# Latent attention: keys, rope and query latent from one 96-column stationary tile

### What is the reference?

```
def _L1_attn_ref(h_t, W_DQ, b_DQ, ..., W_O, b_O):
    D_MODEL, N_HEADS, D_K, D_C, D_HR = (256, 8, 128, 32, 32)
    ...
    c_q = h_t @ W_DQ + b_DQ
    c_kv = h_t @ W_DKV + b_DKV
    q_c = (c_q @ W_UQ + b_UQ).reshape(b, s, N_HEADS, D_K).transpose(0, 2, 1, 3)
    k_c = (c_kv @ W_UK + b_UK).reshape(b, s, N_HEADS, D_K).transpose(0, 2, 1, 3)
    v_c = (c_kv @ W_UV + b_UV).reshape(b, s, N_HEADS, D_K).transpose(0, 2, 1, 3)
    q_r = (c_q @ W_QR + b_QR).reshape(b, s, N_HEADS, D_HR).transpose(0, 2, 1, 3)
    k_r = (h_t @ W_KR + b_KR)[:, None, :, :]
    ...
    scores = jnp.einsum('bhsd,bhtd->bhst', q, k) * scale
    attn = jax.nn.softmax(scores, axis=-1)
    o = jnp.einsum('bhst,bhtd->bhsd', attn, v_c)
    ...
    return o @ W_O + b_O
```

### What does the change do?

The two weight matrices are copied side by side into one tile of 96 columns, in a slot of the inject buffer that the scan has left: keys and rope in columns 0 to 63, the query latent in columns 64 to 95. GpSimd does this with two instructions after the scan. The latent products are then one for each token tile and chunk, four in all where there were eight, and they write partitions 0 to 95 of bank 3. ScalarE and VectorE both wait for the last of them.

```diff
@@ semaphores
-    cq_mm cq_saved kk_mm kk_saved ...
+    w_lat lat_mm cq_saved kk_saved ...
@@ -217,6 +217,7 @@
         gated_t = inject[:, 0, :]
+        w_lat = inject[:, 2, 0:2 * (QROW + LAT)].rearrange("p (c n) -> p c n", c=2)
         gated = inject[:, 1, :].rearrange("p (t c k) -> p t c k", t=T, c=CH)
@@ -438,6 +439,10 @@ GpSimd, behind buv_rep
+
+            pool.wait_ge(s["injected"], counted(STEPS - 1))
+            pool.tensor_scalar(w_lat[:, :, 0:QROW], w_kv, 1.0, 1.0, ALU.mult, ALU.mult).then_inc(s["w_lat"], 1)
+            pool.tensor_scalar(w_lat[:, :, QROW:QROW + LAT], w_dq, 1.0, 1.0, ALU.mult, ALU.mult).then_inc(s["w_lat"], 1)
@@ -684,8 +689,8 @@ ScalarE
-            act.wait_ge(s["cq_mm"], 1)
-            act.activation(cq[QROW:QROW + LAT, :], BK[1][QROW:QROW + LAT, 0:SEQ], ACT.Identity,
+            act.wait_ge(s["lat_mm"], 1)
+            act.activation(cq[QROW:QROW + LAT, :], BK[3][QROW:QROW + LAT, 0:SEQ], ACT.Identity,
                            bias=lcols[QROW:QROW + LAT, COLS["bdq"][0]:COLS["bdq"][0] + 1]).then_inc(s["cq_saved"], 1)
@@ -1091,15 +1096,13 @@ TensorE
             pe.wait_ge(s["bias_folded"], 1)
+            pe.wait_ge(s["w_lat"], 2)
             for t in range(T):
                 tile_turned(2, t)
                 for c in range(2):
 
-                    last_q = pe.matmul(BK[1][QROW:QROW + LAT, t * P:(t + 1) * P], w_dq[:, c, :], x_t[:, c, t * P:(t + 1) * P], start=c == 0, stop=c == 1)
-                    last = pe.matmul(BK[3][0:LAT + ROPE, t * P:(t + 1) * P], w_kv[:, c, :], x_t[:, c, t * P:(t + 1) * P], start=c == 0, stop=c == 1)
-                if t == T - 1:
-                    last_q.then_inc(s["cq_mm"], 1)
-                    last.then_inc(s["kk_mm"], 1)
+                    last = pe.matmul(BK[3][0:QROW + LAT, t * P:(t + 1) * P], w_lat[:, c, :], x_t[:, c, t * P:(t + 1) * P], start=c == 0, stop=c == 1)
+            last.then_inc(s["lat_mm"], 1)
@@ -1564,7 +1567,7 @@ VectorE
             turned(2)
-            dve.wait_ge(s["kk_mm"], 1)
+            dve.wait_ge(s["lat_mm"], 1)
             dve.wait_ge(s["kones"], 3)
             dve.tensor_scalar(kk[0:LAT + ROPE, :], BK[3][0:LAT + ROPE, 0:SEQ], col("bkv", 0, LAT + ROPE), None, ALU.add).then_inc(s["kk_saved"], 1)
```

More of the change, by code:

```diff
@@ L161 @@
     buv_rep fold_mm fold_saved bias_folded abs_done scale_step tern_step tern_ready head_consts kones
-    cq_mm cq_saved kk_mm kk_saved ckvn_mm ckvn_saved head_mm head_saved scored maxed max_scaled pexp rinv p_normed p_normed_pool p_turned
+    w_lat lat_mm cq_saved kk_saved ckvn_mm ckvn_saved head_mm head_saved scored maxed max_scaled pexp rinv p_normed p_normed_pool p_turned
     pt_act pt_dve pv_mm o_act o_dve out1_mm
```

### What does the profiler show before the change?

One profiled execution on the slowest core, in us unless ns is written; L12 is line 12 of the kernel. 1 busy time (PEld: TensorE's weight loads), 2 busy tenths in 40 slices (PEclk: granted clock), 3 DMA queues, 4 the chain that ended last, 5 costly groups with the idle time before them and its releaser, 6 DMA issues.

```text
span 229.2 us, 3436 instructions; the slowest of 8 cores (225.5 to 229.2 us)
## 1 busy us (share of the span) xinstructions
PE 201.8 (88%) x1258; PEld 152.9 (67%) x1258; DVE 160.0 (70%) x259; ACT 132.4 (58%) x312; POOL 111.7 (49%) x100
## 2 busy tenths in 40 slices
PE   7399937889789998999987998999999799999884
PEld 4275624779678887888876766767765577466551
DVE  3249699999699999999997759442596523762511
ACT  2066859669999979999960132213683113572341
POOL 1300008999999999999998033040000106340120
PEclk9679995899999999999999999997999979999999
DMA  5993699930020004000000000000000000000001
GB/s 103 299 334 132 40 321 298 355 133 3 0 71 24 1 0 140 1 0 3 0 0 3 1 0 0 3 0 0 0 0 3 0 0 0 1 3 0 4 0 46
DMA packets 2227, 13.31 MB, mean 58 GB/s; under 512 B 266, under 2 KB 674, under 8 KB 1826
## 3 DMA queue, kind: packets, MB, share of 16 engines
q1 hardware_dynamic: 2210, 13.09, 19.3%
HBM read 12.80 MB, written 0.29 MB: 57 GB/s over the span
## 4 chain that ended last, share of the span: by engine, by line
PE 54%; DVE 15%; ACT 15%; POOL 5%; issue 4%; DMA 4%; SPq 0%; DVEq 0%; ACTq 0%
PE ps L916 8%; PE ps L935 6%; ACT soft_region L621 4%; DMA inproj_sb<-inproj_dram 4%; DVE xc_region L1335 4%; PE ps L1118 3%; POOL ro_region L412 3%; PE ps L1140 3%; DVE state L1402 3%; PE ps L1262 3%; PE ps L1206 3%; ACT inject L548 2%; ACT b_region L621 2%; PE ps L1108 2%; PE ps L771 2%
## 5 line engine op out<-in xcount | busy, mean ns | idle before, releaser
L412 POOL TENSOR_TENSOR ro_region<-state,b_region 128x1024 f32<-128x1024 f32 x20 | 47.4, 2382 | 0.2 <-DVE state L1402 0.2
L916 PE MATMUL ps<-head_sb,inject 128*128 128x128 f32 x256 | 35.9, 285 | 6.9 <-ACT inject L548 2.7
L916 PEld LDWEIGHTS ps<-head_sb,inject 128*128 128x128 f32 x256 | 29.6, 146 | 13.2 <-issue 4.8
L1402 DVE TENSOR_TENSOR_SCAN state<-soft_region,ps 128x1024 f32<-128x1024 f32 x16 | 36.0, 2271 | 0.8 <-ACT soft_region L621 0.8
L621 ACT ACTIVATE soft_region<-delta_region,a_neg 128x255 f32<-128x255 f32 x84 | 35.3, 502 | 2.2 <-DVE soft_region L1341 2.2
L935 PE MATMUL ps<-head_sb,ro_region 128*128 128x128 f32 x256 | 33.3, 274 | 1.0 <-POOL ro_region L412 1.0
L445 POOL TENSOR_TENSOR rstd_sb<-var_sb,half_c 128x1 f32<-128x1 f32 x10 | 5.5, 554 | 56.3 <-DVE var_sb L1503 56.3
L935 PEld LDWEIGHTS ps<-head_sb,ro_region 128*128 128x128 f32 x256 | 28.5, 141 | 3.6 <-issue 2.3
L400 POOL TENSOR_SCALAR inject<-inproj_sb,bt 128x512 f32<-128x512 f32 x34 | 23.4, 706 | 0.0
L621 ACT ACTIVATE b_region<-delta_region,a_neg 128x255 f32<-128x255 f32 x44 | 18.8, 504 | 0.0
L548 ACT ACTIVATE inject<-inproj_sb,bt 128x512 f32<-128x512 f32 x28 | 18.6, 716 | 0.0
(11 more groups left out here) (252 smaller groups left out, 387.0 us busy)
## 6 DMA issues: line engine op xcount, KB each, us to landing
layers_sb<-layers_dram SPq DMA_DIRECT2D x1, 4072.0 KB, 23.0
context_sb<-context_dram SPq DMA_DIRECT2D x1, 2517.0 KB, 18.3
b_region<-c_scratch SPq DMA_DIRECT2D x2, 768.0 KB, 7.8
inproj_sb<-inproj_dram SPq DMA_DIRECT2D x1, 1024.0 KB, 8.8
b_region<-c_scratch SPq DMA_DIRECT2D x2, 512.0 KB, 5.9
proj_sb<-proj_dram SPq DMA_DIRECT2D x1, 896.0 KB, 11.3
b_region<-c_scratch SPq DMA_DIRECT2D x2, 256.0 KB, 5.0
rows<-rows_dram SPq DMA_DIRECT2D x1, 512.0 KB, 23.4
```

Of the source, the lines that this page charges most:

```text
L412: pool.tensor_tensor(chunks(readout[:, step % RO, :]), chunks(state[step % HBUF]), c_rows[:, n:n + 1, :].broadcast_to([P, CH, SEQ]), ALU.m ...
L916: last = pe.transpose(INJECT[step % 2][:, c * SEQ + t * P:c * SEQ + (t + 1) * P], inject[:, step % INJ, t * DIN + c * P:t * DIN + (c + 1) ...
L1402: dve.tensor_tensor_scan(state[step % HBUF][:, lo:hi][:, way], decay[step % DBUF][:, lo:hi][:, way], INJECT[step % 2][:, lo:hi][:, way], 0 ...
```

### How long did it take before?

| | us |
|---|---|
| time, median of 3 runs | 231.93 (230.46 to 232.15) |
| the profiled execution's own time | 230.97 |
| its span on the slowest core (core 4) | 229.2 |
| its spans on all cores | 225.5 to 229.2 |
| TensorE busy | 201.8 (88%) |
| VectorE busy | 160.0 (70%) |
| ScalarE busy | 132.4 (58%) |
| GpSimd busy | 111.7 (49%) |

### What did the forecast say?

The prediction took TensorE to bound the kernel where the change acts. It summed 1.4 us from the stage and 0.5 us from the clock to 1.9 us saved, for 230.0 us, range 228.3 to 231.7.

### What happened to the run time?

The kernel now needs 1.1% less time.

The changed kernel took 228.77 us (median of 4 runs, 228.20 to 229.18) where the kernel before took 231.75 (4 runs, 230.46 to 232.15). The ratio is 0.9888 with a 95% interval of 0.984 to 0.9936: faster by 1.1%, 2.6 us, with 1.5 to 3.7 inside the interval. Forecast were 230.0 us with 228.3 to 231.7, so the time lies inside the range. Compared a second time, with 13 executions against 29, the same change gave 0.9901 (0.9871 to 0.9931), 2.3 us. Medians are of all executions of a kernel, ratios and their intervals of those in the faster of the chip's two states alone, so a ratio need not be the quotient of the medians beside it.

A forecast was written before the change was run, and what follows sets the result against it.

The forecast's parts named there:

- The pace of a pass: Latent products: one 96-column tile, always in the same place, runs near a full tile's pace, four products in about 1.0 us.
- The copy of the query latent: ScalarE's 0.47 us copy out of PSUM, today half hidden, becomes bare before the heads, which start at about 154.0 us.
- The building of the tile: Two copies on idle GpSimd right after the scan, even at 0.7 us each, end in time and cost nothing.
- The clock: Behind the stage, half rate loses core 4 about 1.1 us; a denser stage may spare some cores, counted as 0.5 us.
- The way to the other side: TensorE's new 0.4 us gap before the heads draws half clock onto more cores, eating 3 us, for 233 us; slower 0.06.
- The stage's term: From the latent products to the heads: heads start 1.4 us sooner, 1.0 at today's pace, and all behind moves along.

### Why was the prediction right, and which of its terms were too small?

The main cause is shown. The four wide products start the heads of the latent attention 1.50 us sooner after the same event, on each of the eight cores (9.22 us before, 7.72 with the change), and TensorE's work from there on hangs on the heads: from the first head to the end a core takes nearly the same time in both kernels, apart from stretches at half rate (72.1 us before and 72.0 to 72.4 with the change, on the cores with one such stretch). The change measured 0.9888 of the time before (0.984 to 0.9936), and 0.9901 (0.9871 to 0.9931) when measured again with more runs: 2.3 to 2.6 us. The forecast was 230.0 us, 1.9 below the kernel before, and 228.77 lies in its range of 228.3 to 231.7; but the likelier outcome was put within 1% (0.56, against 0.38 for more), and the ratio of 0.9888 is just beyond it.

**The pace of a pass: right, with its reason.** The prediction held that one tile that stays in its place would run near the pace of a full tile, four products in about 1.0 us for the 2.79 us of eight. They took 1.01. That the change of tile is what cost was tested without merging anything: with the eight products of before sorted by tile, 16 passes took 0.99 + 1.02 = 2.01 us in place of 2.79, and the heads started 0.78 us sooner. Seven changes of tile became one, so a change costs about 0.78 / 6 = 0.13 us here. In the alternating order the weight loads idle for 0.17 to 0.21 us ahead of each product, in the sorted one only where the tile changes. The Trainium skill has a rule for this in TensorEngine Tiling (Array Packing), Key Properties: changing the tiling mode, not only the tile, drains TensorE; a 128x32 and a 128x64 tile are two modes there. This trace agrees, with the 0.17 or 0.18 us of a pass in the alternating order and 0.12 to 0.13 in the sorted one. The two tiles also differ in their place and PSUM bank, and no run separates these.

**The gain in two halves.** Sorting gives 0.78 us of the 1.50. The other 0.72 is merging: it takes a further 2.01 - 1.01 = 1.00 us of products away and gives 0.28 back, since the query latent's copy of 0.47 us is no longer covered by the key products. In time the two are not told apart: sorting alone measured 0.9949 (0.9918 to 0.9979), and its interval overlaps that of the whole change.

**The copy of the query latent: right.** The prediction read it as half hidden before, where the trace has it wholly behind TensorE's work. It set it bare on the chain of the changed kernel and had the heads at about 154.0 us for products that begin at 152.32, 1.7 us behind their start. The chain has the copy in it, and the heads start 154.97 - 153.30 = 1.67 us behind the first weight load. The forecast saving of 1.4 us was 1.50.

**The building of the tile: right, priced too high.** It was put at up to 0.7 us for each copy on GpSimd; they took 0.30 and 0.24 us, with 5.22 us of idle time behind. With only these copies added to the kernel before, the ratio was 0.999 (0.9958 to 1.0022).

**The clock: a term that fits, but is not shown.** The prediction read a fall to 0.54 on the slowest core behind this stage, put its loss at about 1.1 us from one stretch of 2.4 us, and counted 0.5 us as gain because some cores would be spared. A fall costs more than that: the same 16 passes of the scores take 5.34 us on a core that falls and 3.65 on one that does not, 1.69 us. The stretch showed only part of the fall. How often cores fall at the scores differs from kernel to kernel. In two traces of eight cores with the eight products as they were, 3 of 16 cores fell. In three traces with the new stage (two of the changed kernel, one with TensorE's wait before the heads filled) 0 of 24 did. With the eight products sorted by tile it was 0 of 8, and with sixteen fillers (full-width products on constants) in front of heads that start later still, 0 of 8. But with every wide product made twice, 4 of 8 fell, the mean granted clock went down from 0.9626 to 0.9579, and the time went back to that of before (ratio 1.0006) though the heads were 0.62 us earlier. So what stands in front of the heads can cost clock behind them. That the change itself spares falls is weak: 3 of 16 against 0 of 24 may be chance, and the sorted order had none either.

How much of the time this makes is open. The falls at the scores that are gone would be 3 / 16 x 1.69 = 0.3 us on the mean core. They are not the only ones: a further stretch at half rate that begins 27 to 30 us behind the first head, worth about 1.7 us too, struck 10 of the 16 cores with the products as they were and 15 of the 24 with the new stage, so there the change spared nothing. The interval of the repeated comparison, 1.6 to 3.0 us, leaves 0.1 to 1.5 us above the stage's 1.50. The mean span of a core went down by 2.07 us. The mean granted clock rose by 0.0012, which is 0.0012 x 226 = 0.3 us of full-rate work, with a standard error as large as that. The prediction's 0.5 us fits into this; that it was this and not the chance of which executions were compared is argued, not shown, and as far as the traces go its size was luck.

The Trainium skill, in TensorE: Matmul & The Clock Gate, Why this matters for your kernels, names idle gaps of the engine as what lowers its throughput in mid-kernel. The traces here show a fall without one: on core 4 of the kernel before TensorE was busy without a break from 142.0 to 157.6 us, and then its granted clock was 0.54, most of it half rate, up to 160.0 us.

**The way to the other side: ruled out for this kernel.** It was that the new gap of TensorE before the heads, 0.34 us, would draw the half clock onto more cores, for 233 us. Filled with three more fillers, the gap was gone from the chain and the time stayed: 228.61 us, and 228.42 with the gap in the same comparison. With the gap, 0 of 16 cores fell at the scores.

The sum, 1.9 us, was somewhat short of the 2.3 to 2.6 measured. The stage's term was 0.1 us short; the rest, 0.3 to 0.6 us, belongs to the clock or to the scatter between executions, and the intervals leave open which.

### What carries over to other kernels?

Small products that alternate between stationary tiles of different widths pay for every change of tile: sort them by tile first (that alone gave 0.78 us here), and merge them when they share the moving operand. Count what the merged result holds back, here 0.28 us, because its first consumer now waits for all of it. When the time is that of the slowest of several cores, measure a stage by its own start and end on each core; a fall of the clock on one core, 1.69 us, weighs as much here as the 1.50 us that the stage gave.

### What did the runs show of the hardware that was not expected?

A pass over 128 columns takes about the same time with a stationary tile of 32, 64 or 96 columns as long as its width and place do not change: 0.99, 1.02 and 1.01 us for eight. Where 32 and 64 columns alternate, the weight loads idle for 0.17 to 0.21 us ahead of each product. Making each of the four wide products twice moved the heads by 0.87 us and the time by 1.9 us (230.30 against 228.42, not compared side by side; ratios 1.0006 and 0.9901), with a mean granted clock of 0.9579 against 0.9622: 0.87 us more in front of the heads cost about twice that by the end. The traces show a core's way from the first head to the end in steps: 70.3 to 70.7 us without a stretch at half rate (but for a short one at the very end on some cores), 72.0 to 72.4 with one and 73.7 to 73.8 with two; two cores at a granted clock of 0.81 took 75.3.
